# Gated cross-attention and soft-tree block: a schedule of its own for the first batch of the second stage

### Which function is being tuned?

```python
q = (layernorm(x) @ Wq.T + bq)     # (8, 16 heads, 512, 32); k and v come from ctx_1024
attn = softmax(einsum('bhqd,bhkd->bhqk', q, k) / sqrt(32))
x = x + tanh(g_xattn) * (einsum('bhqk,bhkd->bhqd', attn, v) @ Wo.T + bo)
gate = sigmoid((layernorm(x) @ ffn_Wq.T) @ routers.T)              # 255 nodes
leaf_prob = product of gate or 1 - gate along each root-to-leaf path # 256 leaves
x = x + tanh(g_ffn) * ((leaf_prob @ leaf_values) @ Wout_w.T + Wout_b)
```

### What does the change do?

Batch 0 of the second stage gets a set of tables of its own (PE_FIRST, ACT_FIRST, DVE_FIRST, A_FIRST); the other batches keep theirs. For groups 0, 1 and 2 of batch 0, GpSimd no longer adds the two pair sums; TensorE instead takes both pair sums into the denominators (8 matmuls in place of 4). TensorE no longer waits for the last folded weight before the first `score_b`; it waits for it at place 9, ahead of its first side job. On GpSimd the initial credits are given before its wait for the end of the first stage, and `sum_ready` starts with three credits. The rest of the diff, left out here, passes the destination bank as an argument.

```diff
--- before.py
+++ after.py
@@ -210,21 +210,40 @@
             63: (("lo", 0, 2), ("lt", 1, 1),),
         }
         A_UNITS = (1, 1, 1, 0, 2, 1, 1, 1, 1, 1, 0, 1, 0, 0, 2, 2, 0, 1, 1, 2, 0, 2, 2, 0, 2, 0, 2, 0, 0, 2, 1, 1, 1, 1, 1, 1, 1, 1, 1, 0, 2, 1, 1, 1, 1, 2, 0, 2, 0, 2, 0, 0, 0, 2, 1, 1, 1, 1, 0, 2, 2, 2, 1, 1)
+        PE_FIRST = {
+            9: (("max", 0, 1),), 11: (("pv", 0, 0),), 21: (("pv", 0, 1),), 23: (("den", 0, 0),), 25: (("max", 0, 2),),
+            30: (("pv", 0, 2),), 37: (("max", 0, 3),), 39: (("pv", 0, 3),), 41: (("den", 0, 1),), 43: (("pv", 0, 4),),
+            51: (("pv", 0, 5),), 53: (("den", 0, 2),), 55: (("max", -1, 0),), 62: (("pv", 0, 6),),
+        }
+        ACT_FIRST = {
+            10: (("max", 0, 1),), 26: (("max", 0, 2),), 29: (("den", 0, 0),), 35: (("hi", 0, 0),),
+            39: (("max", 0, 3),), 41: (("den", 0, 1),), 48: (("hi", 0, 1),), 58: (("max", -1, 0),),
+            60: (("den", 0, 2),), 62: (("hi", 0, 2),),
+        }
+        DVE_FIRST = {
+            30: (("norm", 0, 0),), 40: (("lo", 0, 0),), 43: (("norm", 0, 1),), 53: (("lo", 0, 1),),
+            61: (("norm", 0, 2),), 62: (("lo", 0, 2),),
+        }
+        A_FIRST = (1, 1, 1, 1, 1, 1, 1, 1, 1, 1, 1, 1, 2, 0, 1, 1, 1, 1, 1, 1, 0, 2, 0, 2, 1, 1, 1, 1, 1, 1, 1, 1, 1, 1, 1, 1, 1, 1, 1, 1, 2, 0, 0, 2, 1, 1, 1, 1, 2, 1, 1, 0, 2, 0, 2, 0, 1, 1, 1, 1, 1, 1, 0, 2)
         RSTD_TILES = (slice(0, 3), slice(3, 4))
         BANK_KINDS = ("max", "den", "o", "rt", "z", "lt", "y")
-        takers = [(kind, n) for at in range(64) for kind, ago, n in PE_JOBS.get(at, ()) if kind in BANK_KINDS]
-        bank_of = {job: bank_g[k % 2] for k, job in enumerate(takers)}
-        last_taker = {}
-        for at in range(64):
-            for kind, ago, n in PE_JOBS.get(at, ()):
-                if kind in BANK_KINDS:
-                    last_taker[takers.index((kind, n)) % 2] = (kind, ago, n)
+        PLANS = {"full": (PE_JOBS, ACT_JOBS, DVE_JOBS, A_UNITS)}
+        PLANS["first"] = (PE_FIRST, ACT_FIRST, DVE_FIRST, A_FIRST)
+        def places(jobs):
+            return [job for at in range(64) for job in jobs.get(at, ())]
+        takers = {plan: [job for job in places(tables[0]) if job[0] in BANK_KINDS] for plan, tables in PLANS.items()}
+        bank_of = {(plan, *job): bank_g[k % 2] for plan, jobs in takers.items() for k, job in enumerate(jobs)}
+        last_taker = {plan: {k % 2: job for k, job in enumerate(jobs)} for plan, jobs in takers.items()}
         def jobs_at(table, at, back, has_next):
             return [(kind, b_ago, n) for kind, b_ago, n in table.get(at, ()) if b_ago <= back and (b_ago >= 0 or has_next)]
-        def pass_a_units(b, at, has_next):
-            first = NT * A_LEAD + sum(A_UNITS[:at])
-            return [(b + v // 64, v % 64 // 16, v % 16 // NT, v % NT) for v in range(first, first + A_UNITS[at])
+        def pass_a_units(plan, b, at, has_next):
+            units = PLANS[plan][3]
+            first = NT * A_LEAD + sum(units[:at])
+            return [(b + v // 64, v % 64 // 16, v % 16 // NT, v % NT) for v in range(first, first + units[at])
                     if has_next or v < 64]
+        SUM_LEFT_OUT = ((0, 0), (0, 1), (0, 2),)
+        def sum_left_out(b, c):
+            return isinstance(b, int) and (b, c) in SUM_LEFT_OUT
         def term_pairs():
             return ((0, 0), (0, 1), (1, 0))
         def stacks_free(eng):
...
                 taken = {"o": x1_ready, "rt": rnT_lo_ready, "z": z_taken, "lt": lpT_lo_ready, "y": out_ready}[kind]
                 return taken, NT * b + n + 1
             held = [None, None]
-            def take_bank(kind, b, n):
-                s = takers.index((kind, n)) % 2
+            def take_bank(plan, kind, b, ago, n):
+                s = takers[plan].index((kind, ago, n)) % 2
                 if held[s]:
                     pe.wait_ge(*held[s])
-                held[s] = reader_of(kind, b, n)
-                return bank_of[kind, n]
-            def transpose_max(b, c):
+                held[s] = reader_of(kind, b - ago, n)
+                return bank_of[plan, kind, ago, n]
+            def transpose_max(dst, b, c):
                 g = GB * b + c
-                dst = take_bank("max", b, c)
                 pe.wait_ge(max_taken, RING + 16 * g + 16)
                 nc.tensor.transpose(dst[0:HG * NT, 0:P], rowmax[:, c % 2, :], ident[:]).then_inc(max_transposed, 1)
-            def denominators(b, c, dst=None, pairs=(1,)):
+            def denominators(dst, b, c, pairs=(1,)):
                 g = GB * b + c
-                if dst is None:
-                    dst = take_bank("den", b, c)
+                if sum_left_out(b, c):
+                    pairs = (0, 1)
                 if len(pairs) == 1:
                     pe.wait_ge(sum_ready, g + 1)
                 else:
@@ -507,61 +525,61 @@
                         last = nc.tensor.matmul(dst[:], aT[a][:, k, t * P:(t + 1) * P], wo[m][:, k, :],
                                                 start=k == 0 and n == 0, stop=k == KC - 1 and n == 2)
                 return last
...
-            def iteration(b, back, has_next):
-                for s in range(2):
-                    kind, ago, n = last_taker[s]
-                    held[s] = reader_of(kind, b - 1 - ago, n) if ago < back or ago < 0 else None
+            side_jobs = {"o": project_out, "rt": transpose_rn, "z": route, "lt": transpose_lp, "y": leaf_out,
+                         "max": transpose_max, "den": denominators}
+            def iteration(b, back, has_next, plan="full", before="full"):
+                if plan != "first":
+                    for s in range(2):
+                        kind, ago, n = last_taker[before][s]
+                        held[s] = reader_of(kind, b - 1 - ago, n) if ago < back or ago < 0 else None
                 for at in range(64):
                     u, i = at // NT, at % NT
                     score_b(b, u // NT, u % NT, i)
-                    for unit in pass_a_units(b, at, has_next):
+                    for unit in pass_a_units(plan, b, at, has_next):
                         score_a(*unit)
-                    for kind, ago, n in jobs_at(PE_JOBS, at, back, has_next):
-                        side_jobs[kind](b - ago, n)
+                    if plan == "first" and at == min(PLANS[plan][0]):
+                        phase0_over(pe)
+                    for kind, ago, n in jobs_at(PLANS[plan][0], at, back, has_next):
+                        if kind == "pv":
+                            prob_v_pair(b - ago, n)
+                        elif kind == "o_rest":
+                            project_rest(bank_of[plan, "o", ago, n], b - ago, n)
+                        else:
+                            side_jobs[kind](take_bank(plan, kind, b, ago, n), b - ago, n)
             for n in range(N_PREP):
                 fold_weights(n)
                 if n == 4:
                     pe.wait_ge(max_taken, RING + 16)
                     nc.tensor.transpose(bank[2][0:HG * NT, 0:P], rowmax[:, 0, :], ident[:]).then_inc(max_transposed, 1)
             pe.wait_ge(ones_row_set, GB)
-            pe.wait_ge(prep_taken, N_PREP)
-            phase0_over(pe)
-            iteration(0, 0, True)
-            iteration(1, 1, True)
+            iteration(0, 0, True, plan="first")
+            iteration(1, 1, True, before="first")
             with pe.Fori(2, B - 1) as b:
                 iteration(b, 2, True)
             iteration(B - 1, 2, False)
             last = B - 1
             prob_v_pair(last, 2 * GB - 1)
             for s in range(2):
-                kind, ago, n = last_taker[s]
+                kind, ago, n = last_taker["full"][s]
                 pe.wait_ge(*reader_of(kind, last - ago, n))
             def end_transpose_lp(b, t, dst):
...
-            def iteration(b, back, has_next):
+                    evac_lt(b, n, src, None)
+            def iteration(b, back, has_next, plan="full"):
                 for at in range(64):
                     u, i = at // NT, at % NT
                     exp_scores(b, u // NT, u % NT, i)
-                    for kind, ago, n in jobs_at(ACT_JOBS, at, back, has_next):
-                        act_job(kind, b - ago, n)
+                    for kind, ago, n in jobs_at(PLANS[plan][1], at, back, has_next):
+                        act_job(kind, b - ago, n, bank_of.get((plan, kind, ago, n)))
             phase0_over(act)
             act.wait_ge(w_lo["o"], 1)
-            iteration(0, 0, True)
+            iteration(0, 0, True, plan="first")
             iteration(1, 1, True)
             with act.Fori(2, B - 1) as b:
...
                 if kind == "y":
-                    add_ffn(b, n, bank_of["y", n])
-            def iteration(b, back, has_next):
+                    add_ffn(b, n, src)
+            def iteration(b, back, has_next, plan="full"):
                 for at in range(64):
-                    for unit in pass_a_units(b, at, has_next):
```

(77 more changed lines are left out.)

### What did one profiled run look like?

The page is one execution under the profiler, slowest core; times in us unless marked ns, Lnnn a source line. Parts: engine busy times, 40 slices in busy tenths (PEclk is TensorE's granted clock), DMA queues, the critical chain, the costliest instruction groups (busy, mean ns, idle before and its releaser), DMA issues.

```text
span 1003.1 us, 16082 instructions
## 1 busy us (share of the span) xinstructions
PE 950.8 (95%) x4828; PEld 634.8 (63%) x4828; DVE 624.2 (62%) x1068; ACT 528.9 (53%) x993; POOL 581.2 (58%) x257
## 2 busy tenths in 40 slices
PE   3999999999998989999999999999999999999785
PEld 2888888888874433556565665576566566665364
DVE  3644344444348667587777778777778777775342
ACT  4332232223311566477568558657748747757632
POOL 3432133123320578758966967868867867876802
PEclk9999999999999899999999999999999999999997
DMA  8685866788599243733554446446354463440011
GB/s 285 239 286 194 308 251 200 262 307 283 182 287 239 66 102 92 172 75 74 149 127 105 126 111 141 106 125 139 92 147 107 102 168 74 103 129 2 18 66 42
DMA packets 96434, 152.58 MB, mean 152 GB/s; under 512 B 8848, under 2 KB 26896, under 8 KB 96400
## 3 DMA queue, kind: packets, MB, share of 16 engines
q1 hardware_dynamic: 95376, 151.88, 53.9%
q10 hardware_dynamic: 1024, 0.26, 0.1%
HBM read 93.13 MB, written 58.72 MB: 151 GB/s over the span
## 4 chain that ended last, share of the span: by engine, by line
PE 82%; DMA 5%; DVE 4%; POOL 4%; ACT 3%; issue 2%; ACTq 0%; SPq 0%; POOLq 0%; DVEq 0%
PE bank L370 35%; PE bank L454 12%; PE bank L392 11%; PE bank L464 10%; PE bank L507 8%; DMA q_stack<-negmax 3%; PE bank L364 3%; PE bank L500 2%; DVE rowmax L861 2%; POOL pair_sum L1077 2%; ACT raw L696 1%; POOL pair_sum L1082 1%; DMA k_stack<-kT_split 1%; DMA x_in<-in_x 1%; POOL lp L1097 0%
## 5 line engine op out<-in xcount | busy, mean ns | idle before, releaser
L861 DVE TENSOR_REDUCE rowmax<-bank 128x1 f32<-128x512 f32 x512 | 333.4, 685 | 123.9 <-PE bank L392 122.3
L696 ACT ACTIVATE raw<-bank 128x512 f32<-128x512 f32 x512 | 291.8, 597 | 171.1 <-PE bank L454 159.1
L1077 POOL TENSOR_TENSOR pair_sum<-raw 128x2048 f32<-128x2048 f32 x64 | 294.0, 4595 | 150.8 <-ACT raw L696 92.4
L454 PE MATMUL bank<-q_stack,k_stack 97*128 97x512 f32 x512 | 219.4, 443 | 9.5 <-ACT raw L696 3.6
L392 PE MATMUL bank<-k_stack,q_stack 96*128 96x512 f32 x512 | 195.1, 421 | 5.3 <-DVE rowmax L861 2.6
L454 PEld LDWEIGHTS bank<-q_stack,k_stack 97*128 97x128 f32 x512 | 96.1, 191 | 117.3 <-ACT raw L696 48.5
L1082 POOL TENSOR_TENSOR pair_sum<-pair_sum 128x2048 f32<-128x2048 f32 x31 | 142.5, 4598 | 2.4
L1035 POOL TENSOR_TENSOR cT_lo<-c_in,cT_hi 128x512 fp32r<-128x512 f32 x32 | 42.4, 1357 | 148.7 <-ACT cT_hi L651 148.7
L464 PE MATMUL bank<-raw,v_sb 128*32 128x512 f32 x1024 | 125.7, 610 | 0.1
L392 PEld LDWEIGHTS bank<-k_stack,q_stack 96*128 96x128 f32 x512 | 97.9, 192 | 43.2 <-DVE rowmax L861 22.1
L464 PEld LDWEIGHTS bank<-raw,v_sb 128*32 128x32 f32 x1024 | 27.0, 110 | 60.1 <-issue 48.3
(11 more groups left out here) (128 smaller groups left out, 1601.1 us busy)
## 6 DMA issues: line engine op xcount, KB each, us to landing
q_stack<-qT_split SPq DMA_DIRECT2D x96, 256.0 KB, 4.1
k_stack<-kT_split SPq DMA_DIRECT2D x96, 256.0 KB, 6.4
x_in<-in_x SPq DMA_DIRECT2D x9, 1024.0 KB, 6.3
c_in<-in_ctxT SPq DMA_DIRECT2D x8, 1024.0 KB, 6.0
qT_split<-stage_hi SPq DMA_DIRECT2D x32, 256.0 KB, 5.5
qT_split<-stage_lo SPq DMA_DIRECT2D x32, 256.0 KB, 5.7
x_plus_bias<-x_in SPq DMA_DIRECT2D x8, 1024.0 KB, 6.2
kT_split<-stage_hi SPq DMA_DIRECT2D x32, 256.0 KB, 3.7
```

Of the source, the lines that this page charges most:

```text
L454: nc.tensor.matmul(bank_b[i % 2][:], k_stack[0:STACK + 1, c, i, j * P:(j + 1) * P], q_stack[0:STACK + 1, c, i, :], start=True, stop=True). ...
L696: nc.scalar.activation(prob[:, j, i * S:(i + 1) * S], bank_b[i % 2][:], ACT.Exp, scale=SCALE).then_inc(exp_done, 1)
L861: nc.vector.reduce_max(rowmax[:, c % 2, 4 * i + t:4 * i + t + 1], bank_a[t % 2][:], AX_X).then_inc(max_taken, 1)
L1077: nc.gpsimd.tensor_tensor(pair_sum[:, h, :], prob[:, 2 * h, :], prob[:, 2 * h + 1, :], ALU.add).then_inc(pair_ready, 1)
```

### What were the times without the change?

| | us |
|---|---|
| time, median of 3 runs (1005.82 to 1006.43) | 1006.42 |
| time of the profiled execution | 1005.0 |
| span of the profiled execution | 1003.1 |
| TensorE busy / VectorE / ScalarE / GpSimd | 950.8 / 624.2 / 528.9 / 581.2 |
| L454, `score_b`, 512 matmuls | 219.4 |
| L392, `score_a`, 512 matmuls | 195.1 |
| L861, row maxima, 512 | 333.4 |
| L696, exponentials, 512 | 291.8 |
| L1077, `add_pair`, 64 | 294.0 |
| L1082, `add_all`, 31 | 142.5 |

### Faster or slower?

Change in run time: -0.72%.

The median is 999.47 us (995.21 to 1001.84, 7 runs) against 1006.42 us (1004.0 to 1009.64, 7 runs): ratio 0.9928, 95% interval 0.9905 to 0.9952. The profiled execution took 996.44 us, its span is 994.6 us against 1003.1 us.

What follows compares the result with a forecast made beforehand. The prediction took batch 0 as bound by the order of three streams, no engine. Terms 42, 8, 4, 3 and about 2 gave 59 to 60 us, 6 less, 7 with the start: 999.8 us, between 996.0 and 1003.6.

Steps and rivals of the forecast that it cites:

- No engine bounds batch 0, only the order of the streams: Second stage, batch 0: VectorE busy 42.9 and ScalarE 41.2 of 66.2 us; the order of three streams through two banks each binds.
- Batch 0 takes 59 to 60 us, six less: Second stage, batch 0: its 64 places, about 66 us before, were to take 59 to 60 us, 6 us less.
- An even place costs one row maximum, 0.65 us: Batch 0: with nearly one block for the maxima per place, a plain place costs 0.65 us; 64 of them make 42.
- the rival that was named for a slower kernel: Faster batch 0: maxima row and batch 1 keys arrive late, TensorE has 3.1 us more; stalls, 1009 us; slower given 0.05.
- GpSimd's pair sum and sum of pair sums, 9.2 us in a row, hold TensorE at one place: Batch 0 chain of waits: these two adds hold TensorE once for 9.2 us; three sums of 4.6 us go, freeing GpSimd.
- The price that the prediction put on leaving them out: Batch 0 denominators: without three sums, TensorE pays three more times 1.04 us, 3.1 us.
- The first scores ahead of the last folded weight, 1.2 us: Start of the second stage: ScalarE can start right after the last folded weight, 325.5 against 326.9 us, about 1.2 us.
- The first 9 us at half clock cost another 2 or so: Start of batch 0: the first 9.2 us at a granted clock of 0.51 add another 2 us or so.
- The later batches pass it on whole: Second stage after batch 0: later batches, about 79 us each and bound by TensorE, should pass the whole gain on.

### Why was the prediction right, and which steps were not?

The main cause of the measured 7 us: in batch 0 of the second stage, no engine was the limit; the instruction streams of TensorE, VectorE and ScalarE held each other up. The change spaces the score blocks for the row maxima evenly, moves the jobs of the batch to places where their inputs are there and where their outputs are needed, and leaves out the sums that would come too late for those places. TensorE then waits less, and its clock falls less: the stretch from the first score to the first output projection of batch 1 shrank from 88.9 to 81.8 us. The spacing and the sums left out are each needed: with the old spacing put back alone the kernel took 1004.43 us, with the sums put back alone 1011.32 us, with the old places and no sums 1013.11 us, against 999.47 us for the change and 1006.42 us before; the new spacing alone in the old kernel took 1006.32 us. Whether the moved jobs are needed too was not run by itself; that the sums cannot be left out without them is read from the waits in item 4.

A batch has 64 places, one block of final scores each.

1. "No engine bounds batch 0, only the order of the streams": right. VectorE was busy for 42.9 of 66.2 us before and for 49.6 of 66.5 us after.

2. "Batch 0 takes 59 to 60 us, six less": near. Its 64 places took 67.0 us before and 61.7 us after, so the sum was about 2 us short; which of its terms was, the runs don't show. From the first score to the side job at place 4 of batch 1 it took 71.0 us before and 65.6 us after, 5.3 less; another 1.7 us came at places 4 to 19 of batch 1, where the clock fell for about 3 us before (one set of probabilities times v took 3.17 us there and 1.85 us after) and did not after.

3. "An even place costs one row maximum, 0.65 us": this was the right term to build on. In the changed kernel nine row maxima stand back to back, 5.83 us for nine places:

```profile
354.65 5.83 DVE L879 TENSOR_REDUCE rowmax<-bank 128x1 f32<-128x512 f32 x9 [0.77 <-PE bank L411]
```

With the old spacing put back the whole 7.0 us of the stretch to the output projection was lost. But it was not alone sufficient, which a sum of terms does not say: put alone into the old kernel the new spacing gave 0.7 us in the wrong direction, within its uncertainty, most likely because the row of maxima of the last group then came 2.8 us late and the clock fell after it. That is the mechanism of the rival that was named for a slower kernel (a faster batch reaches places whose row of maxima is not there yet); in the changed kernel, with this transposition at place 37 for 42, TensorE had no such wait.

4. "GpSimd's pair sum and sum of pair sums, 9.2 us in a row, hold TensorE at one place": wrong. They stood on the chain of waits, but TensorE's wait for them was 0.75 us in all. A stretch of the chain says what ended last, not what its removal would give back. Leaving out the sums in the old places (with the early start) made the kernel 6.5 us slower, since the next group's pair sum then had to wait for the denominators (GpSimd idle for 14.1 us), an exponential for that (3.5 us) and TensorE for the exponential (4.3 us). In the new places they had to go: there they cost 8.4 us of TensorE's waits and 11.9 us of time. The price that the prediction put on leaving them out, three times 1.04 us of TensorE, was three times 0.81 us on the chain (1.85 for 1.04).

5. "The first scores ahead of the last folded weight, 1.2 us": seen in the trace (first exponential at 325.5 for 326.9 us), not in the medians. With the old wait back the changed kernel took 999.15 us; with the early start alone the old one took 1006.07 us against 1006.60 us.

6. "The first 9 us at half clock cost another 2 or so": the clock was the term that was sized too small, since it fell more than once. Between first score and that projection TensorE ran 12.5 us at the lower level before, 6.7 us after, and 24 and 27 us in the two kernels that were slower. At that level a score takes 0.43 us and at the higher one 0.23 to 0.24, about half, so the 5.8 us less are worth at most 2.9 of the 7.0 us; the other 4 or more are the order itself. This division is an estimate, since no run held the clock while the waits changed. Not all of the 5.8 us are the change's: the low stretch behind the first score lasted 9.1 us before and 6.7 us after, but 6.0 us in the old kernel with the new spacing alone, which was no faster. Over whole executions the clock and the time go together too: in 38 runs of the kernel before, 0.001 of mean granted clock goes with 1.0 us by a straight line through them (1001.6 us at 0.989, 1013.5 us at 0.979), and the mean was 0.985 in those and 0.989 in the seven runs after. That is no proof that 4 us of the gain are the clock: in the two profiled runs about half of the difference in time at the lower level lies behind the projection, where both took the same time.

7. "The later batches pass it on whole": right. From place 19 of batch 1 to the end it took 588.4 and 588.3 us.

The predicted 999.8 us met the 999.47 us because the sum was built on the cost of an even place (item 3) and item 4 was no term of it. That it met it so closely is partly luck: the 0.7 us by which batch 0 fell short of its six were made up by the fall of the clock in batch 1 that no longer came, which was not foreseen, the 1.2 us of the start cannot be told from zero in the medians, and the interval of the gain itself reaches from 4.8 to 9.6 us.

The Trainium skill, "TensorE: Matmul & The Clock Gate", section "Wait — 56ns, not 53.3ns?", gives start to start of 512 columns as 426.7 ns at 1.2 GHz and 215.7 ns at 2.4 GHz. The traces agree in the first, 0.43 us for each score at a granted clock of 0.5; at full clock the score blocks of 97 rows stand on the chain with 0.23 to 0.24 us, somewhat more.

### What carries over to other kernels?

Price a removed wait by what the engine at the head of the chain waited for it, not by the length of the instructions on the chain; and ask what the removed step set free, here half of a buffer. Where several in-order streams feed each other through two buffers, try a new order of the jobs, their spacing and the work left out as one change: the even spacing alone was worth nothing (1006.32 us for 1005.58 us), the sums left out with only the early start beside them a loss (1013.11 us for 1006.60 us), the early start alone nothing that could be measured; the moved jobs alone were not tried. Look at the granted clock in every stretch, since here waits of TensorE of 2.8 to 4.3 us stood at the head of 7 to 16 us at little over half the clock.

### What did the runs show of the hardware?

A fall of TensorE's clock came on top of the longer waits. With the old places and no sums a wait of 4.3 us lay at the head of 12 us at a mean granted clock of 0.57, with the new places and the sums back one of 3.8 us at the head of 16 us at 0.57, with the new spacing alone one of 2.8 us ahead of 7 us at 0.54. A long wait is not the only thing that comes before a fall: in the kernel before the clock was at the lower level from 410.0 to 413.4 us, with no gap between TensorE's matmuls above 0.8 us in the 25 us ahead of it. The runs of one kernel differ by up to 12 us (1001.6 to 1013.5 us in the kernel before), and their mean granted clock differs along with it, 0.989 to 0.979.
